# Decoder kernel, feed-forward stage: the gate function ahead of the cached keys' copies, gate and up products between the inner transposes

**Trace summary.** The page is one execution under the profiler, slowest core; times in us unless marked ns, Lnnn a source line. Parts: engine busy times, 40 slices in busy tenths (PEclk is TensorE's granted clock), DMA queues, the critical chain, the costliest instruction groups (busy, mean ns, idle before and its releaser), DMA issues.

```text
span 1225.8 us, 17569 instructions
## 1 busy us (share of the span) xinstructions
PE 1108.4 (90%) x5812; PEld 886.3 (72%) x5818; DVE 876.2 (71%) x1489; ACT 599.0 (49%) x1218; POOL 491.2 (40%) x360
## 2 busy tenths in 40 slices
PE   3976865589999999999999999979899999988998
PEld 2433332276888888888888888757888889877887
DVE  6999987976777777786868777655666666656344
ACT  2524423325666656575656565543665656552110
POOL 1370000104664646464646555441656565440000
PEclk9798987899999999999999999999999999998999
DMA  8373254011001110101010100140103030210121
GB/s 321 117 222 130 61 190 153 9 52 65 26 23 52 31 51 30 45 23 56 18 64 17 38 18 14 60 137 26 59 18 89 18 88 0 69 69 13 69 103 68
DMA packets 40900, 83.10 MB, mean 68 GB/s; under 512 B 10195, under 2 KB 18900, under 8 KB 37524
## 3 DMA queue, kind: packets, MB, share of 16 engines
q1 hardware_dynamic: 39252, 77.24, 19.3%
q0 software_dynamic: 1600, 5.24, 1.3%
HBM read 71.59 MB, written 10.22 MB: 67 GB/s over the span
## 4 chain that ended last, share of the span: by engine, by line
PE 79%; DVE 9%; ACT 4%; issue 3%; DMA 3%; POOL 1%; SPq 0%; ACTq 0%; DVEq 0%; POOLq 0%
PE PS L1694 20%; PE PS L1696 20%; PE PS L1695 20%; PE PS L1824 9%; PE PS L1553 2%; PE PS L1584 1%; PE PS L1885 1%; PE PS L1896 1%; PE PS L1556 1%; DMA arena<-ek_dram 1%; PE PS L1537 1%; DMA ev_dram<-arena 1%; ACT arena L896 1%; PE PS L1679 1%; DVE blkamax L1098 1%
## 5 line engine op out<-in xcount | busy, mean ns | idle before, releaser
L664 POOL TENSOR_TENSOR arena<-arena,rsum 128x768 f32<-128x768 f32 x192 | 283.1, 1475 | 385.7 <-DVE rsum L1359 385.7
L911 ACT ACTIVATE PTH<-PS 128x384 fp32r<-128x384 f32 x384 | 167.8, 490 | 250.4 <-PE PS L1824 250.0
L1354 DVE TENSOR_REDUCE nmax<-PS 128x1 f32<-128x768 f32 x192 | 182.9, 953 | 123.5 <-PE PS L1696 122.2
L1404 DVE TENSOR_TENSOR PTL<-PS,PTH 128x384 fp32r<-128x384 f32 x384 | 194.3, 547 | 7.9 <-ACT PTH L911 7.2
L896 ACT ACTIVATE arena<-PS,nmax 128x768 f32<-128x768 f32 x192 | 174.1, 907 | 27.9 <-DVE nmax L1354 27.3
L1824 PE MATMUL PS<-identf,arena 128*128 128x128 f32 x1152 | 158.4, 273 | 6.1 <-POOL arena L664 3.9
L1824 PEld LDWEIGHTS PS<-identf,arena 128*128 128x128 f32 x1152 | 130.1, 140 | 9.7 <-POOL arena L664 6.4
L651 POOL TENSOR_TENSOR WQL<-arena,WQH 128x512 fp32r<-128x512 f32 x44 | 57.6, 1311 | 65.9 <-ACT WQH L724 65.9
L1694 PE MATMUL PS<-PTH,VSH 128*128 128x512 f32 (+1 forms) x198 | 81.1, 409 | 2.4 <-DVE OTL L1375 2.0
L1694 PE MATMUL PS<-WOH,OTH 128*128 128x512 f32 (+1 forms) x180 | 75.7, 420 | 6.5 <-DVE OTL L1434 3.3
L1696 PE MATMUL PS<-PTH,VSL 128*128 128x512 f32 (+1 forms) x198 | 76.4, 386 | 0.0
(11 more groups left out here) (258 smaller groups left out, 2536.7 us busy)
## 6 DMA issues: line engine op xcount, KB each, us to landing
arena<-in_wo SPq DMA_DIRECT2D x12, 1024.0 KB, 4.8
arena<-in_wq SPq DMA_DIRECT2D x44, 256.0 KB, 2.7
arena<-in_expert_w SPq DMA_DIRECT2D x8, 1024.0 KB, 4.8
arena<-in_wgu SPq DMA_DIRECT2D x11, 512.0 KB
arena<-v_dram SPq DMA_DIRECT2D x8, 384.0 KB, 3.4
arena<-in_wd SPq DMA_DIRECT2D x4, 704.0 KB
arena<-in_ctx SPq DMA_DIRECT2D x4, 512.0 KB, 3.5
arena<-in_ctx_t SPq DMA_DIRECT2D x2, 1024.0 KB, 11.4
```

The lines of the kernel that those rows point to most:

```text
L664: pool.tensor_tensor(PR[:, u % 4, :], PR[:, u % 4, :], rsum[:, u % 4:u % 4 + 1].broadcast_to([P, KEYS]), ALU.mult).then_inc(s["pn_ready"], 1)
L911: act.activation(fr(PTH[:, (u // 4) % 2, 3 * half:3 * half + 3, u % 4 * P:(u % 4 + 1) * P]), bank(B_PT[half])[:, 0:3 * P].rearrange("p (k ...
L1354: dve.tensor_reduce(nmax[:, slot:slot + 1], SC[pair][:, 0:KEYS], AX.X, ALU.max, negate=True)\
L1404: dve.tensor_tensor(fr(PTL[:, (u // 4) % 2, ks, cols]), bank(B_PT[half])[:, 0:3 * P].rearrange("p (k c) -> p k c", k=3), PTH[:, (u // 4) % ...
```

**Old kernel.**

| | before |
|---|---|
| time, median of 3 (lowest to highest) | 1228.6 us (1226.17 to 1229.77) |
| the profiled execution | 1227.68 us, span 1225.8 us |
| busy share: PE, DVE, ACT, POOL | 90%, 71%, 49%, 40% |
| mean granted TensorE clock | 0.964 |
| TensorE busy in 188 to 196 us / 222 to 238 us | 0.58 of 8 us / 7.88 of 16 us |
| granted clock in 188 to 196 / 196 to 204 / 212 to 222 / 238 to 252 us | 0.64 / 0.72 / 1.00 / 0.64 |

**Computes.**

```python
def _mx_linear(x, w):                      # blocks of 32 along the contraction
    return jnp.matmul(_mx_quant(x, 3), _mx_quant(w, 1).T)

def _L0_ffn_ref(x, w_gate, w_up, w_down):  # w_gate, w_up 1376 x 512, w_down 512 x 1376
    gate = _mx_linear(x, w_gate)
    up = _mx_linear(x, w_up)
    inter = jax.nn.silu(gate) * up
    return _mx_linear(inter, w_down)
...
x = x + _L0_ffn_ref(_layernorm(x, axis=-1), L0_ffn_w_gate, L0_ffn_w_up, L0_ffn_w_down)
x = x + _L1_attn_ref(_layernorm(x, axis=-1), ..., L1_attn_k_cache, L1_attn_v_cache, L1_attn_block_idx)
```

**Modification.**

- A second gate buffer, so that block r uses SG[r % 2].
- Separate semaphores for the gate products and the up products; the gate function waits only for the former.
- ScalarE runs a small Silu on constants at the start of the section, then the gate function of block 0, then that of block 1 ahead of the last input block's copy; the key copies go behind the inner copies of blocks 0 (one piece), 1 (one) and 2 (two), and so does the wait for the spill.
- TensorE: gate products of block 1 ahead of the last input transpose, its up products behind it; then for each r: first part of the inner transposes, gate products of r + 2, second part, up products of r + 2, down products of r.
- VectorE waits for the inner transposes of the block before (they read IQ) only at the last of the six passes, which writes IQ.

```diff
         HQT = at(34048, 2048, BF16).rearrange("p (k t) -> p k t", k=KT)
         CSD = at(38144, 1024).rearrange("p (b f) -> p b f", b=B)
-        SG = at(38144, IP)
+        SG = [at(38144, IP), at(24576, IP)]
         I8 = at(43776, IP, F8)
...
             qs_ready dzs_ready row_summed cn_used csum_psum csum_used q1_ready at_psum at_ready b_psum b_used
             wexp_ready wx_shifted tops_ready amax_ready step_ready magic_ready caps_ready wq_capped wq8_ready wt_psum wt_ev ectx_psum ectx_ev
-            hq_ready hqt_psum hqt_ready gu_psum tanh_ready up_used sg_free iq_ready iqt_psum iqt_ready
+            hq_ready hqt_psum hqt_ready gate_psum up_psum tanh_ready up_used sg_free iq_ready iqt_psum iqt_ready
             down_psum down_used
...
             def gate_tanh(r):
-                act.wait_ge(s["gu_psum"], r + 1)
-                if r:
-                    act.wait_ge(s["sg_free"], r)
-                act.activation(SG, PS[:, 0:3, :].rearrange("p a n -> p (a n)")[:, 0:IP], ACT.Silu)\
+                act.wait_ge(s["gate_psum"], r + 1)
+                if r >= 2:
+                    act.wait_ge(s["sg_free"], r - 1)
+                act.activation(SG[r % 2], PS[:, 0:3, :].rearrange("p a n -> p (a n)")[:, 0:IP], ACT.Silu)\
                    .then_inc(s["tanh_ready"], 1)
-            def inner_transposed(r):
-                for part, (k0, k1) in enumerate(((0, 8), (8, IT))):
-                    act.wait_ge(s["iqt_psum"], 2 * r + part + 1)
-                    act.activation(IQT[:, k0:k1, :],
-                                   bankb(6)[:, 0:(k1 - k0) * P].rearrange("p (k c) -> p k c", c=P),
-                                   ACT.Copy).then_inc(s["iqt_ready"], 1)
-
-
-            act.wait_ge(s["spilled"], 32)
-            act.wait_ge(s["kc_in"], 16 * NSEL)
-            for b in range(0, NSEL, 4):
-                act.activation(fr(KCH[:, b:b + 4]), KC[:, b:b + 4], ACT.Copy).then_inc(s["kch_ready"], 1)
+            def inner_transposed(r, part):
+                k0, k1 = ((0, 8), (8, IT))[part]
+                act.wait_ge(s["iqt_psum"], 2 * r + part + 1)
+                act.activation(IQT[:, k0:k1, :],
+                               bankb(6)[:, 0:(k1 - k0) * P].rearrange("p (k c) -> p k c", c=P),
+                               ACT.Copy).then_inc(s["iqt_ready"], 1)
+
+
+            act.wait_ge(s["consts"], 2)
+            act.activation(logit[:, 0, 0:RT], minus_half[:], ACT.Silu).then_inc(s["act_chain"], 1)
             gate_tanh(0)
             for r in range(1, RT):
+                if r == RT - 1:
+                    gate_tanh(1)
                 quantised_out(r, 6 + r % 2, "hqt_psum", "hqt_ready")
             for r in range(RT):
-                if r + 1 < RT:
-                    gate_tanh(r + 1)
-                inner_transposed(r)
+                inner_transposed(r, 0)
+                if r + 2 < RT:
+                    gate_tanh(r + 2)
+                inner_transposed(r, 1)
+                if r == 0:
+                    act.wait_ge(s["spilled"], 32)
+                    act.wait_ge(s["kc_in"], 16 * NSEL)
+                for b in ((0,), (4,), (8, 12), ())[r]:
+                    act.activation(fr(KCH[:, b:b + 4]), KC[:, b:b + 4], ACT.Copy).then_inc(s["kch_ready"], 1)
                 act.wait_ge(wq_in[r], 16)
...
                     weight_grid(c + 1)
-            def act_quant(dst, src, n, q8, natural):
+            def act_quant(dst, src, n, q8, natural, transposed_parts=0):
...
                 else:
                     q8 = q8.rearrange("p (e b) -> p e b", e=MX)
+                    if transposed_parts:
+                        dve.wait_ge(s["iqt_psum"], transposed_parts)
                 return dve.tensor_tensor(dst.rearrange("p (e b) -> p e b", e=MX), q8,
...
             for r in range(RT):
                 dve.wait_ge(s["tanh_ready"], r + 1)
-                dve.tensor_tensor(SG, SG, PS[:, 3:6, :].rearrange("p a n -> p (a n)")[:, 0:IP], ALU.mult)\
+                dve.wait_ge(s["up_psum"], r + 1)
+                sg = SG[r % 2]
+                dve.tensor_tensor(sg, sg, PS[:, 3:6, :].rearrange("p a n -> p (a n)")[:, 0:IP], ALU.mult)\
                    .then_inc(s["up_used"], 1)
                 dve.wait_ge(s["up_used"], r + 1)
-                if r:
-                    dve.wait_ge(s["iqt_psum"], 2 * r)
-                act_quant(IQ, SG, IP, I8, False).then_inc(s["iq_ready"], 1)
+                act_quant(IQ, sg, IP, I8, False, 2 * r).then_inc(s["iq_ready"], 1)
                 dve.sem_inc(s["sg_free"], 1)
...
             WIDTHS = [(0, 512), (512, 1024), (1024, IP)]
-            def gate_up(r):
+            def half_products(r, half):
+                for w, (c0, c1) in enumerate(WIDTHS):
+                    for k in range(KT):
+                        mm = pe.matmul(bank(3 * half + w)[:, 0:c1 - c0], HQT[:, k, r * P:(r + 1) * P],
+                                       WGU[:, k, half * IP + c0:half * IP + c1], start=k == 0, stop=k == KT - 1)
+                return mm
+
+            def gate(r):
                 pe.wait_ge(s["hqt_ready"], r + 1)
                 if r:
                     pe.wait_ge(s["tanh_ready"], r)
+                half_products(r, 0).then_inc(s["gate_psum"], 1)
+
+            def up(r):
+                if r:
                     pe.wait_ge(s["up_used"], r)
-                for half in range(2):
-                    for w, (c0, c1) in enumerate(WIDTHS):
-                        for k in range(KT):
-                            mm = pe.matmul(bank(3 * half + w)[:, 0:c1 - c0], HQT[:, k, r * P:(r + 1) * P],
-                                           WGU[:, k, half * IP + c0:half * IP + c1], start=k == 0, stop=k == KT - 1)
-                mm.then_inc(s["gu_psum"], 1)
+                half_products(r, 1).then_inc(s["up_psum"], 1)
+
+            def inner_transposed(r, part):
+                if part == 0:
+                    pe.wait_ge(s["iq_ready"], r + 1)
+                if r or part:
+                    pe.wait_ge(s["iqt_ready"], 2 * r + part)
+                k0, k1 = ((0, 8), (8, IT))[part]
+                for n in range(k0, k1):
+                    mm = pe.transpose(bankb(6)[:, (n - k0) * P:(n - k0 + 1) * P], IQ[:, n * P:(n + 1) * P], identb[:])
+                mm.then_inc(s["iqt_psum"], 1)
             def down(r):
-                pe.wait_ge(s["iq_ready"], r + 1)
-                for part, (k0, k1) in enumerate(((0, 8), (8, IT))):
-                    if r or part:
-                        pe.wait_ge(s["iqt_ready"], 2 * r + part)
-                    for n in range(k0, k1):
-                        mm = pe.transpose(bankb(6)[:, (n - k0) * P:(n - k0 + 1) * P], IQ[:, n * P:(n + 1) * P],
-                                          identb[:])
-                    mm.then_inc(s["iqt_psum"], 1)
                 pe.wait_ge(s["iqt_ready"], 2 * r + 2)
...
                 mm.then_inc(s["down_psum"], 1)
-            gate_up(0)
+            gate(0)
+            up(0)
             for r in range(1, RT):
+                if r == RT - 1:
+                    gate(1)
                 ffn_input(r)
+            up(1)
+            pe.wait_ge(s["hqt_ready"], RT)
             for r in range(RT):
-                if r + 1 < RT:
-                    gate_up(r + 1)
-                if r == 0:
-                    pe.wait_ge(s["hqt_ready"], RT)
+                inner_transposed(r, 0)
+                if r + 2 < RT:
+                    gate(r + 2)
+                inner_transposed(r, 1)
+                if r + 2 < RT:
+                    up(r + 2)
                 down(r)
```

**Outcome.** About level: a run takes 0.38% less time than it did.

| | before | changed |
|---|---|---|
| time, median (lowest to highest), 15 runs each | 1229.19 us (1224.01 to 1235.50) | 1224.74 us (1218.32 to 1226.97) |
| ratio, 95% interval | | 0.9962 (0.9945 to 0.9978) |
| the profiled execution, span, mean granted clock | 1227.68 us, 1225.8 us, 0.964 | 1226.97 us, 1224.9 us, 0.961 |

The kernel is 4.45 us faster; the interval is 2.7 to 6.8 us of 1229.19.

The account below looks back on a forecast made before the run. The prediction took VectorE to bound the changed section and TensorE everything after it. Terms 5.5 + 2.3 - 1.5 = 6.3 us less gave 1228.6 - 6.3 = 1222.3 us, 8 times in 10 within 1218.8 and 1226.5 us.

Parts of the forecast that it names:

- VectorE sets the pace of the section: Where the change acts, VectorE works 9.5 us per row block without a gap, while TensorE and ScalarE have idle time.
- 5.5 us from the first gate function: Before block 0's gate-times-up product, VectorE could begin at about 189.0 us instead of 194.53 us, saving 5.5 us.
- 2.3 us from the two later waits for the gate function: Running the next gate function during quantisation removes VectorE's two later waits, saving 2.3 us.
- A wait of 1.5 us for the first down product: VectorE would wait some 1.5 us, as the down product now follows products of the block two ahead.
- The strongest way to a slower kernel: Low clock in every step: TensorE needs about 15.5 us per block, kernel about 1231.4 us; any slower result given 0.04.
- VectorE's step of 9.5 us: For one row block, gate-times-up product to end of last quantisation pass, 194.53 to 204.06 us, without a gap.
- A tail of 7.5 us that stays: From the last quantised block to the added down product, about 7.5 us, unchanged.
- Everything behind moves ahead whole: Everything after the section's tail is bound by TensorE and moves ahead whole.

**Why the prediction was right, and which of its terms were not.**

The forecast was 1222.3 us (1218.8 to 1226.5), faster by 6.3 us; measured are 1224.74 us and 4.45 us, with an interval of 2.7 to 6.8 us.

The main cause of the gain is that ScalarE's wait for the spill, its 3.9 us of key copies and its table load no longer stand in front of the first gate function, for which VectorE sat idle 5.5 us. With only that moved, in the kernel before, the kernel took 1223.31 us against 1228.95 us, the whole gain; with only that put back into the changed kernel it took 1228.00 us.

- **VectorE sets the pace of the section: right.** In the changed kernel it goes from the input passes into the four inner steps with no idle time longer than 0.3 us until the last block is quantised.
- **5.5 us from the first gate function: right.** The wait is gone in every kernel that has the copies behind, and is 4.70 us where they were put back. The key copies fit into ScalarE's idle time, and VectorE did not wait for them.
- **2.3 us from the two later waits for the gate function: they went, but what they gave was half given back.** With the new order the profile has no such wait. With the key copies moved and the old order kept, VectorE waited 2.1 us in three places, yet reached the quantised last block only 1.0 us later than in the full change. With the new order and the copies put back in front, VectorE's passes lost 1.8 us to GpSimd's. In time, the order of the products with its second buffer is not to be told from nothing: 0.95 us with the copies in front (ratio 0.9961 to 1.0007), and behind them 0.9953 without the new order against 0.9962 with it.
- **A wait of 1.5 us for the first down product: too large.** It was 0.26 us. Gate products right behind the transposes took about 3.9 us partly at the low clock, then the up and down products 2.54 us each at full rate, so TensorE was done just behind VectorE. (The up products are those of the block two ahead.) The strongest way to a slower kernel, a low clock in every step, did not come: it was 1.00 between 203.4 and 220.3 us of the span and low again (0.61 in 222 to 238 us) only when no gate and up products were left.
- **VectorE's step of 9.5 us taken as fixed: wrong by 1.2 us.** With the waits gone, GpSimd's subtraction of the query weights, which used to fall inside the reduction, meets two other passes (2.18 instead of 1.62 us, 0.84 instead of 0.19 us). Starting it one and two copies earlier on ScalarE put one short pass back to 0.19 us and lengthened others, and the section stayed as long (77.04 and 77.11 us). The forecast had no term for this. It is about what the forecast had put too much on the wait for the down product (1.5 instead of 0.3 us), so that the two cancel in the sum is luck.
- **A tail of 7.5 us that stays: 8.2 us**, since all of the last down product ran at the low clock (4.83 instead of 4.24 us). In other executions of nearly the same section it was 7.2 to 7.8 us.
- **Everything behind moves ahead whole: not shown by one profile.** The wait for the first gate function and the two later ones, less the wait for the first down product, the collisions with GpSimd and the longer tail, 5.5 + 2.3 - 0.3 - 1.2 - 0.6, is 5.7 us, and the section in the profile is 5.8 us shorter. Its rest took 983.9 us against 980.2, because the same 5198 matmuls were busy for 947.90 instead of 942.35 us, with a lower granted clock in the stretches with gaps (0.83 against 0.87 and 0.86). Of these 3.7 us, 1.3 were lost within 15 us behind the section, where the first 64 products took 15.78 instead of 14.05 us. In five profiles of the same rest it took 976.7 us (clock in two of its stretches with gaps 0.87 and 0.90) to 984.1 us (0.79 and 0.83).

The 1.3 us between the section's 5.8 and the median's 4.45 lie within the interval. Whether the new order of the products makes the clock behind it lower more often stays open, but the record has signs of it. Those 64 products took 15.8 to 15.9 us in both kernels that have the new order and the copies behind, and 14.05 us in the other three, one profile each. The mean clock of the execution was 0.965 or more in 8 of 12 runs with the copies behind and the old order, and in 1 of 15 of the changed kernel. If so, the new order gives back behind the section what it saves in it, and moving the copies alone would have been the better change; 1223.31 against 1224.74 us does not decide that. At like mean clock, 0.960 or 0.961, six runs each of the changed kernel and of the one before have medians of 1225.1 and 1229.8 us, 4.7 apart, which shows neither a loss behind the section nor its absence.

**What to carry to other kernels.**

Look at the engine that sets the pace, find its longest single wait, and follow it through to what the waited-for engine did first: here a wait for a DMA and copies whose first reader came some 50 us later stood in front of one activation. When waits of 1 to 2 us remain after that, weigh the reordering that removes them against what the freed engine will then meet: passes on GpSimd that used to fall into harmless places. Judge the section by its own ends, not by the span, when the rest of the kernel moves by more than the effect.

**What the runs showed of the hardware.**

- **GpSimd and VectorE hold each other off, and it depends on the pass.** A GpSimd subtraction of 1.27 us ran inside VectorE's reduction of 2.7 to 2.8 us with neither longer by more than 0.1 us. A pass on only 44 columns that began during such a subtraction ended with it (0.84 and 1.08 us instead of 0.19), and where GpSimd came second, against the pass that multiplies two SBUF operands, its own took 2.52 us. The Trainium skill, "SBUF — State Buffer", section "Who interferes with whom", has this: a VectorE instruction with two SBUF inputs contends with a GpSimd instruction that reads SBUF, `tensor_scalar` can enter a mode that takes the shared ports, a reduction never does, and who issues first decides who waits. The traces agree in all four; the pass with two SBUF operands that began 0.70 us before a subtraction ended took 2.18 instead of 1.62 us.
- **A table load is cheap once it is off the path.** It took 1.28 us in every trace, and a small Silu on constants put it where ScalarE was waiting anyway. The Trainium skill, "ScalarE: Activation LUTs", section "What ACT_TABLE_LOAD costs", states about 1283 ns for the load, and about 2.66 us for a switch with the drain. The traces agree on the load; in the kernel before only 1.31 us passed from the end of the last key copy (191.77 us) to the start of the gate function (193.08 us), and the measurement holds here.
- **The granted clock goes with most of the spread.** Of 29 runs of the kernel before, the six at a mean clock of 0.965 took 1224.3 to 1225.5 us and the ten at 0.958 or less 1229.0 to 1233.6 us; the slowest of all, 1235.6 us, had 0.960. That spread is larger than the change measured here.
